# Two-layer graph attention on 8 cores: VectorE's one mask of a halved tile becomes two instructions of two heads each

### What does this kernel compute?

```python
def reference(x, adj, ...):              # x (16, 512, 256), adj (16, 512, 512) of 0 and 1
    # layer 0: one head, softmax over neighbours only, residual, layer norm
    # layer 1, 8 heads of 32 channels:
    logits = einsum('bhqd,bhkd->bhqk', q, k) / sqrt(32)
    logits = logits + log(clip(adj, 1e-8, None))[:, None, :, :]
    attn = softmax(logits, axis=-1)
    out = einsum('bhqk,bhkd->bhqd', attn, v)
    out = out.transpose(0, 2, 1, 3).reshape(b, n, d) @ Wo.T + bo
    return layer_norm(x + out, gamma, beta)
```

### Which lines change?

On a halved quad VectorE's mask is now two instructions. The first waits for the quad's first exponential and multiplies heads 0 and 1; the second waits for the second exponential and multiplies heads 2 and 3. The second alone counts up the semaphore that TensorE waits for. Only quad 11 of graph 1 takes this path, so the kernel has one VectorE instruction more; GpSimd's masks are as before.

```diff
             def mask(g, quad, pair):
 
                 dve.wait_ge(adj_clipped[g], 1)
+                if halved(g, quad):
+
+                    q = columns(half_of(quad))
+                    for n in range(2):
+                        dve.wait_ge(exp_done, tile_count(g, quad, n))
+                        w = PR[quad % WEIGHT_BUFFERS][:, 2 * n:2 * n + 2, q]
+                        clipped = ADJ[g][:, quad % T, q].unsqueeze(1).broadcast_to([P, 2, N // 2])
+                        mask = dve.tensor_tensor(w, w, clipped, ALU.mult)
+                    mask.then_inc(masked_dve, 1)
+                    return
                 dve.wait_ge(exp_done, tile_count(g, quad, 2 * pair + 1))
                 w, clipped = mask_operands(g, quad, pair)
                 dve.tensor_tensor(w, w, clipped, ALU.mult).then_inc(masked_dve, 1)
```

### What did one profiled run look like?

The page is one execution under the profiler, slowest core; times in us unless marked ns, Lnnn a source line. Parts: engine busy times, 40 slices in busy tenths (PEclk is TensorE's granted clock), DMA queues, the critical chain, the costliest instruction groups (busy, mean ns, idle before and its releaser), DMA issues.

```text
span 160.3 us, 2648 instructions; the slowest of 8 cores (159.2 to 160.3 us)
## 1 busy us (share of the span) xinstructions
PE 149.0 (93%) x932; PEld 92.5 (58%) x932; DVE 112.0 (70%) x238; ACT 95.5 (60%) x184; POOL 79.7 (50%) x87
## 2 busy tenths in 40 slices
PE   5999998999999889998799999999999999999870
PEld 1678877889787466576574355233323234859450
DVE  2146944698377999877769797868997341769873
ACT  3045538506845406069757797897997678967330
POOL 1000820923006804930019699979992370798930
PEclk9999999999999999999999999999999999999996
DMA  4799995000002841514306712660000000001032
GB/s 136 194 278 343 211 322 191 2 0 4 4 0 65 225 105 31 137 41 108 86 0 155 215 31 50 166 177 4 4 0 0 2 4 2 0 4 42 24 119 80
DMA packets 10045, 14.27 MB, mean 89 GB/s; under 512 B 2096, under 2 KB 6064, under 8 KB 10032
## 3 DMA queue, kind: packets, MB, share of 16 engines
q1 hardware_dynamic: 8496, 10.96, 24.0%
q0 software_dynamic: 1536, 3.15, 7.7%
HBM read 6.69 MB, written 1.05 MB: 48 GB/s over the span
## 4 chain that ended last, share of the span: by engine, by line
PE 78%; DVE 9%; ACT 8%; issue 2%; DVEq 0%; POOL 0%; POOLq 0%; ACTq 0%
PE scores L702 11%; PE misc L572 9%; PE misc L625 8%; PE denominators L737 7%; PE values L737 7%; PE misc L670 5%; PE misc L591 4%; PE misc L605 4%; PE scores L697 3%; PE misc L763 3%; PE scores L507 3%; PE values L728 2%; PE denominators L728 2%; PE misc L658 2%; ACT XNH L868 2%
## 5 line engine op out<-in xcount | busy, mean ns | idle before, releaser
L1083 DVE TENSOR_REDUCE mx<-misc 128x1 f32<-128x512 f32 x64 | 40.2, 681 | 4.7 <-PE misc L670 4.7
L436 POOL DMA_DIRECT2D KS<-K1H x32 | 16.1, 507 | 30.9 <-DVE K1L L1025 30.9
L1227 POOL TENSOR_TENSOR PR<-PR,ADJ 128x1024 f32<-128x1024 f32 x10 | 23.7, 2385 | 14.5 <-ACT PR L891 9.3
L891 ACT ACTIVATE PR<-scores 128x512 f32<-128x512 f32 x48 | 26.1, 596 | 8.0 <-PE scores L702 7.6
L702 PE MATMUL scores<-QS,KS 97*128 97x512 f32 x48 | 19.2, 463 | 0.0
L702 PEld LDWEIGHTS scores<-QS,KS 97*128 97x128 f32 x48 | 8.0, 187 | 15.6 <-ACT PR L891 7.8
L625 PE MATMUL misc<-U,P 128*128 128x257 f32 x64 | 15.2, 385 | 0.6 <-DVE X L1062 0.5
L670 PE MATMUL misc<-K1H,Q1H 32*128 32x512 f32 x64 | 13.1, 494 | 1.2 <-ACT ROWS L854 0.6
L914 ACT ACTIVATE scores<-ADJ 128x512 f32<-128x512 f32 x24 | 13.6, 612 | 0.0
L625 PEld LDWEIGHTS misc<-U,P 128*128 128x128 f32 x64 | 11.7, 189 | 3.1 <-issue 1.6
L1096 DVE TENSOR_TENSOR PR<-PR,ADJ 128x1024 f32<-128x1024 f32 x6 | 10.9, 1812 | 3.5 <-ACT PR L891 2.9
(11 more groups left out here) (172 smaller groups left out, 319.6 us busy)
## 6 DMA issues: line engine op xcount, KB each, us to landing
ADJ<-adj_t SPq DMA_DIRECT2D x2, 1024.0 KB, 12.3
KS<-K1H POOLq DMA_DIRECT2D x32, 64.0 KB, 2.3
QS<-Q1H SPq DMA_DIRECT2D x32, 64.0 KB, 2.2
P<-x_t SPq DMA_DIRECT2D x4, 256.0 KB, 7.7
X<-x SPq DMA_DIRECT2D x2, 512.0 KB, 13.9
KS<-K1L POOLq DMA_DIRECT2D x16, 64.0 KB, 2.3
QS<-Q1L SPq DMA_DIRECT2D x16, 64.0 KB, 2.4
out<-X SPq DMA_DIRECT2D x4, 256.0 KB, 2.4
```

The source lines that it names most:

```text
L436: queue.dma_start(stack[row:row + DK, PER_GROUP * group + h, :].bitcast(F32), src[part, group, :].bitcast(F32)).then_inc(loaded[g][group], ...
L891: act.activation(PR[quad % WEIGHT_BUFFERS][:, h, :], ST[n][:], ACT.Exp, scale=SCALE1).then_inc(exp_done, 1)
L1083: dve.tensor_reduce(mx1[g][:, group, h, t:t + 1], misc_bank(g, "max1", group, n)[:], AX.X, ALU.max, negate=True).then_inc(misc_drained["dv ...
L1227: pool.tensor_tensor(w, w, clipped, ALU.mult).then_inc(masked_pool, 1)
```

### How long did it take before?

| | |
|---|---|
| time, median of 3 runs | 162.21 us (162.01 to 162.39) |
| profiled execution, its own time | 162.06 us |
| its span on the slowest core (core 1) | 160.3 us (159.2 to 160.3 over the cores) |
| TensorE matmul busy | 149.0 us, 93% of the span |
| VectorE busy | 112.0 us, 70% |
| ScalarE busy | 95.5 us, 60% |
| GpSimd busy | 79.7 us, 50% |
| chain that ended last | TensorE 78%, VectorE 9%, ScalarE 8% |
| mean granted TensorE clock of core 1 | 0.992 of full speed |

### What happened to the run time?

New time over old: 1.0057, so slower.

| | before | after |
|---|---|---|
| time, median (5 runs each) | 162.21 us (161.85 to 162.39) | 163.03 us (162.74 to 163.35) |
| ratio, 95% interval | | 1.0057 [1.0037, 1.0076] |
| span of the slowest core | 160.3 us | 161.2 us (core 7) |
| VectorE instructions | 238 | 239 |
| VectorE busy | 112.0 us | 113.7 us |

The kernel became 0.57% slower, 0.82 us between the medians. Two lines from the page of after follow: from its part 4 the chain that ended last (share of the span by line), and from its part 5 the group of VectorE's five masks that were not split (busy us, mean ns).

A forecast was written before the change was run, and what follows sets the result against it. TensorE was taken to set the end where the change acts, with one chain behind denominators 11. 162.2 us plus about 1.1 us of delay gave 163.3 us; the forecast was 163.2 us, between 162.1 and 163.5 us.

The forecast's parts named there:

- an earlier end of VectorE's mask buys nothing: At denominators 11: VectorE's mask ends at 150.92 us, just in time for TensorE, which stands still until 149.84 us.
- the first half's early start: VectorE's first half can start near 148.9 us, but GpSimd's mask of quad 10 holds it until 149.84 us.
- exclude each other: VectorE and GpSimd tensor_tensor on SBUF: the last mask ends 1.08 us after GpSimd's mask, 149.84 + 1.08 = 150.92 us.
- the turn passes at the seam: Between VectorE's halves: GpSimd's waiting product runs from 150.39 to 151.53 us, and the second half ends at 152.08 us.
- one case with the roles exchanged: At 149.84 us waiting VectorE got its turn, although GpSimd's next instruction, recorded from 149.79 us, stood ready.
- VectorE's second half keeping the turn: Rival at the seam: mask ends near 150.97 us, time stays at 162.2 us; chance 0.27 for within 0.2%.
- The delay: Denominators 11 start about 1.1 us late, and all behind them is one chain: 162.2 + 1.1 = 163.3 us.
- the slack: TensorE at denominators 11: needs VectorE's mask near 151.2 us; the mask ends at 150.92 us, called just in time.

### Why was the prediction right?

The main cause of the measured outcome is a handover at the seam between the two new instructions. A mask here is the product of the attention weights of a quad (128 key nodes for four heads) with the clipped adjacency. Ahead of this point GpSimd masks quad 10 and VectorE quad 11, the last two, and TensorE sums values 10, then denominators 9, 10 and 11, numbered by quad. The kernel before had one mask instruction of VectorE that, once it had its turn, ran to its end in 1.08 us. The two instructions leave a point between them at which GpSimd's product for graph 0's output, recorded and waiting since GpSimd's own mask ended, goes first. VectorE's mask then ends 2.24 us behind GpSimd's mask in place of 1.08 us, TensorE waits 0.78 us for it where it had waited for nothing, and the tail of each core (from the start of GpSimd's mask of quad 10 to the core's end) is 1.0 us longer on average, in a run time of 163.03 against 162.21 us. With the two instructions kept and only GpSimd's product held back until the mask was done, the ratio to the kernel before was 1.0007 [0.9992, 1.0022]. That is the number that shows it; the same wait in the kernel with one mask instruction gave 0.9996 [0.9983, 1.0009], so it hides nothing.

Point by point:

- It was said that an earlier end of VectorE's mask buys nothing, since TensorE is released by GpSimd's mask of quad 10 and comes to denominators 11 as VectorE's mask ends. The trace of after has the same 0.47 us standstill ahead of values 10; nothing in the change reaches it. That no gain was possible was read from the profile. No run ended this mask earlier, so it isn't tested alone. That the mask was not what TensorE waited for is shown from the other side: with GpSimd's product held back the two parts ended 0.07 us later than the one mask (1.15 against 1.08 us behind GpSimd's), and the 24 matmuls still ran as one group.
- It was said that the first half's early start would be spent waiting for GpSimd's mask. It was: the pair is recorded from 148.72 us, GpSimd's mask ended at 149.59 us. With both parts held until the second exponential the ratio was 1.0053 [1.0036, 1.0070], no different from 1.0057 [1.0037, 1.0076] with the early start.
- The reason given was that a tensor_tensor on VectorE and one on GpSimd, both reading SBUF, exclude each other. Before, a mask of VectorE that met a GpSimd product was recorded with 3.10 us and ended 1.09 us behind it; with no GpSimd product or mask beside it, one of the same shape took 1.22 us. The Trainium skill, SBUF — State Buffer, section "Who interferes with whom", says the same: a VectorE instruction with two SBUF inputs contends with a GpSimd instruction that reads SBUF. The traces agree, in both directions: GpSimd's product, 1.28 us when free, was recorded with 2.27 us before.
- That the turn passes at the seam was inferred from one case with the roles exchanged, in which GpSimd's next instruction stood ready and VectorE, waiting longer, went first. It was the uncertain step, at about 2 in 3, and it held on all 8 cores: the two parts take 3.10 to 3.11 us from recorded start to end on each, against 2.00 to 2.04 us with GpSimd's product held back. The way in which it would have failed, VectorE's second half keeping the turn and the time staying at 162.2 us, did not happen.
- The delay was put at 1.1 us, which on 162.2 us gives 163.3 us; the forecast was written as 163.2 us, 0.1 us below its own sum. The delay came out as 1.0 us in the tails of the cores, and 163.03 us was measured. The parts were right: 0.55 us for each half, 1.14 us for GpSimd's product between them, so 2.24 us from end to end. What was sized wrong is the slack: the mask of the kernel before was taken to end just in time, and it had about 0.17 us to spare. Its end moved by 2.24 - 1.08 = 1.16 us, the start of denominators 11 by 2.28 - 1.29 = 0.99 us. Between the medians it is 0.82 us; the interval of the ratio, 0.6 to 1.2 us, holds the 1.0 us of the cores' tails.

### What carries over to other kernels?

A tensor_tensor instruction of VectorE or GpSimd that reads its inputs from SBUF was here also a reservation: as long as one engine's ran, the other's didn't get in. Before such an instruction is split to start earlier, look at who holds the resource at the earlier start (here GpSimd's mask, so nothing was won) and who stands ready at the seam (here a product of 1.14 us, which could be delayed without loss). If a split is wanted all the same, hold the other engine's work back behind it; here one wait gave the whole loss back.

### What was unexpected?

- GpSimd took a turn at a seam at which VectorE's next instruction stood ready too: that one was recorded from 150.07 us, 0.07 us before the first part ended at 150.14 us, and GpSimd's product from 149.54 us. With the mask in four parts GpSimd did so twice, first with the product and then with the sum that depends on it, recorded from 151.47 us, right behind the product's end at 151.40 us. Waiting work got in ahead of the other engine's next instruction at each seam at which it stood ready. Whether the engine that has waited longer goes first or the two take turns, these runs can't tell: in the cases shown here both would give the same order.
- With the mask in four parts, TensorE stood still for 1.99 us. After that the granted clock fell to about half (0.51 in the projection on core 7, the lower of its two levels, 1.2 of 2.4 GHz) on 5 of 8 cores, 0.3 to 1.1 us after work had resumed, and stayed at full on 3 with the same standstill. Up to the last instruction of an engine it cost the five 1.2 us more than the three. After the 0.78 us of the changed kernel it stayed at 1.00 on all 8 cores through 156 us. The three that kept it are those that came to this stage first (GpSimd's mask of quad 10 from 146.1 to 146.5 us, against 146.8 to 147.6 us on the five). Why the cores differ is open.
